# The causal mask of the transposed scores: a GpSimd select in place of a mask matmul, with the value products later in the step

### What does this kernel compute?

```python
scores = jnp.einsum('bqhd,bkhd->bhqk', q, k) * scale
causal = jnp.tril(jnp.ones((S, S), dtype=bool))
scores = jnp.where(causal[None, None], scores, jnp.finfo(scores.dtype).min)
probs = jax.nn.softmax(scores, axis=-1)
attn = jnp.einsum('bhqk,bkhd->bqhd', probs, v).reshape(B, S, NH * HD)
```

### What does the change do?

In causal units the mask matmul behind the transposed scores goes, and with it the constant `mask_kq`. Instead, once ScalarE has exponentiated all four heads of a quad, GpSimd sets the later keys of the diagonal block to zero by one affine select over 128 partitions x 4 heads x 128 queries, in place in `probs`. The products with the values wait for this select, and in causal units they stand behind the fourth tile of their step, no longer behind the second. The transpose of `pv` and the reciprocal follow one step later, after its first and second tile, and the paired transpose one tile later. The GpSimd parts of `end_a` and `end_b` start two steps later in its program. The mask of the scores that the maxima are taken from stays a matmul.

```diff
-PV_AT = 1
-TURN_AT = 2
+PV_AT = (1, 3)
+TURN_AT = ((LEAD + 4, 2), (LEAD + 5, 0))
...
+        def turn_step(j, lag, c):
+
+            return next((found for b, (at, _) in enumerate(TURN_AT)
+                         if (found := group_behind(j, at + lag, c)) and is_b(found[0]) == b), None)
...
 GpSimd
                 for j in steps(c, beside):
-                    if found := group_behind(j, LEAD + NT, c):
+                    if (found := behind(j, LEAD + 1, c)) and is_b(found[0]):
+
+                        cc, e = found
+                        wait(pool, exp_done, cc * TILES + GH * (e + 1))
+                        at = P * (e % NT)
+                        diagonal = probs[:, e % PT_QUADS, :, at:at + P]
+                        nc.gpsimd.affine_select(diagonal, diagonal, [[0, GH], [1, P]], ALU.is_ge, 0.0, base=0,
+                                                channel_multiplier=-1).then_inc(later_zeroed, 1)
+                    if found := turn_step(j, 0, c):
...
-                "end_a": {-2: end_a_bias, 0: end_a},
+                "end_a": {-2: end_a_bias, 2: end_a},
...
-                "end_b": {0: end_b}, "weights": {0: expert_weights}, "weights_2": {0: expert_weights_2}})
+                "end_b": {2: end_b}, "weights": {0: expert_weights}, "weights_2": {0: expert_weights_2}})
...
 VectorE
-                        found = group_behind(j, LEAD + NT, c)
-                        if found and i == TURN_AT:
+                        found = turn_step(j, 0, c)
+                        at = found and TURN_AT[is_b(found[0])][1]
+                        if found and i == at:
...
-                        if found and i == TURN_AT + 1:
+                        if found and i == at + 1:
...
-                        if found and i == TURN_AT and found[1] % 2:
+                        if found and i == (2, 3)[is_b(found[0])] and found[1] % 2:
...
 TensorE
-                                                   stacks(cc)[0][0:ROWS_EXP, h, q0:S], start=True, stop=not is_b(cc))
-                            if is_b(cc):
-                                ins = nc.tensor.matmul(score_k[n % SK_BUFS][:, q0:q0 + P], ident_bf[:], mask_kq[:],
-                                                       start=False, stop=True)
+                                                   stacks(cc)[0][0:ROWS_EXP, h, q0:S], start=True, stop=True)
                             ins.then_inc(exp_ready, 1)
-                        if i == PV_AT and (found := behind(j, LEAD + 1, c)):
+                        if (found := behind(j, LEAD + 1, c)) and i == PV_AT[is_b(found[0])]:
...
-                            wait(pe, exp_done, cc * TILES + GH * (f + 1))
+                            if is_b(cc):
+                                wait(pe, later_zeroed, (cc - B) * QUADS + f + 1)
+                            else:
+                                wait(pe, exp_done, cc * TILES + GH * (f + 1))
```

More of the change, by code:

```diff
@@ L123, in attention_phase @@
         mask_qk = sb("mask_qk", [P, P], BF16)
-        mask_kq = sb("mask_kq", [P, P], BF16)
         cos_q = sb("cos_q", [P, S])
@@ L195, in attention_phase @@
         bd_v = probs[0:GH * HD, 0, 0, 2 * P:4 * P].rearrange("p (i m) -> p i m", i=2)
-        masks = probs[:, 0, 1, 0:2 * P].rearrange("p (i k) -> p i k", i=2)
+        mask_qk_raw = probs[:, 0, 1, 0:P]
         wo_a_raw = probs[0:GH * HD, 1, 0:2, :].rearrange("p a (g n) -> p (a g) n", n=D)
@@ L207, in attention_phase @@
         first_consts = [(ident[:], "ident"), (bd_q, "bd_q"), (bd_k, "bd_k")]
-        fold_consts = [(masks[:, 0, :], "mask_qk"), (masks[:, 1, :], "mask_kq"), (bd_v, "bd_v"), (wo_a_raw, "wo_a")]
+        fold_consts = [(mask_qk_raw, "mask_qk"), (bd_v, "bd_v"), (wo_a_raw, "wo_a")]
         consts = [(gains[:], "gains"), (bias_o[:], "bias_o"), (wo_b[:], "wo_b"),
@@ L258, in attention_phase @@
         exp_ready, exp_done, pv_quads = sem("exp_ready"), sem("exp_done"), sem("pv_quads")
+        later_zeroed = sem("later_zeroed")
         pv_turned, rec_done, scaled, o_paired = sem("pv_turned"), sem("rec_done"), sem("scaled"), sem("o_paired")
@@ L792, in fold_rest @@
                 dve.wait_ge(fold_in, 16 * len(fold_consts))
-                for dst, src in ((ident_bf[:], ident[:]), (mask_qk[:], masks[:, 0, :]), (mask_kq[:], masks[:, 1, :])):
+                for dst, src in ((ident_bf[:], ident[:]), (mask_qk[:], mask_qk_raw)):
                     nc.vector.tensor_copy(dst, src).then_inc(fold_copied, 1)
@@ L1083, in fold_rest @@
                 ins.then_inc(folded, 1)
-                pe.wait_ge(fold_copied, 5)
+                pe.wait_ge(fold_copied, 4)
             reader = [None]
@@ L1593, in constants @@
     return {
-        "ident": np.eye(P, dtype=np.float32), "mask_qk": later, "mask_kq": later.T,
+        "ident": np.eye(P, dtype=np.float32), "mask_qk": later,
         "cos_q": cos.repeat(P // HD, axis=0), "sin_q": sin.repeat(P // HD, axis=0),
```

### Where does the old version spend its time?

How to read it: one execution, slowest core, us unless ns; L and a number is a source line. 1 busy time by engine, 2 the same in 40 slices (tenths; PEclk the granted TensorE clock), 3 DMA queues, 4 the chain that set the end, 5 groups by cost and what they waited for, 6 DMA issues and landing times. The chain is left out here.

```text
span 850.3 us, 13946 instructions
## 1 busy us (share of the span) xinstructions
PE 704.2 (83%) x4696; PEld 420.0 (49%) x4697; DVE 520.0 (61%) x1174; ACT 397.0 (47%) x708; POOL 274.7 (32%) x362
## 2 busy tenths in 40 slices
PE   0376989789989989979988888874199999999992
PEld 0221322323322323544544444533199999999992
DVE  2456887589889987778777775734623333333330
ACT  1223767356656656645555454530334444444430
POOL 3333344122322412312221201201435555555542
PEclk9756999999999999999999998975589999999997
DMA  8699336611820620623845613421013322223321
GB/s 146 217 313 262 129 117 170 180 50 32 241 71 3 182 79 2 181 82 110 234 144 169 169 57 125 153 72 50 13 34 51 50 45 49 47 47 50 50 38 19
DMA packets 48287, 89.91 MB, mean 106 GB/s; under 512 B 9208, under 2 KB 33788, under 8 KB 47072
## 3 DMA queue, kind: packets, MB, share of 16 engines
q1 hardware_dynamic: 34346, 63.66, 26.1%
q0 software_dynamic: 10944, 22.97, 12.6%
q10 hardware_dynamic: 2948, 2.66, 1.2%
HBM read 54.86 MB, written 34.15 MB: 105 GB/s over the span
## 5 line engine op out<-in xcount | busy, mean ns | idle before, releaser
L760 ACT ACTIVATE probs<-score_k 128x512 f32<-128x512 f32 (+3 forms) x512 | 248.0, 515 | 219.4 <-PE score_k L1209 109.9
L1026 DVE TENSOR_REDUCE neg_max<-score_q 128x1 f32<-128x512 f32 (+3 forms) x512 | 280.4, 580 | 91.7 <-PE score_q L1197 50.1
L1209 PE MATMUL score_k<-w 99*128 99x512 bf16 (+3 forms) x384 | 140.2, 365 | 18.6 <-DMA w<-max_rows 15.2
L1193 PE MATMUL score_q<-w 97*128 97x512 bf16 (+3 forms) x384 | 145.0, 380 | 12.4 <-DVE neg_max L1026 12.3
L1437 PE MATMUL up<-h_t,up_weights 128*128 128x128 f32 x1248 | 148.3, 278 | 0.0
L1437 PEld LDWEIGHTS up<-h_t,up_weights 128*128 128x128 f32 x1248 | 145.2, 195 | 0.1
L1193 PEld LDWEIGHTS score_q<-w 97*128 97x128 bf16 x384 | 38.6, 101 | 111.1 <-DVE neg_max L1026 75.5
L1556 DVE TENSOR_TENSOR g_t<-up,silu 128x512 f32<-128x512 f32 x39 | 27.0, 692 | 103.0 <-ACT silu L1474 103.0
L1468 ACT ACTIVATE up_weights<-w 128x2048 f32 x39 | 74.4, 1911 | 14.7 <-issue 10.1
L1381 POOL DMA_INDIRECT out<-y,rows_o x39 | 62.6, 1604 | 49.8 <-DVE y L1562 48.9
L1474 ACT ACTIVATE silu<-up 128x512 f32<-128x512 f32 x39 | 23.3, 597 | 112.7 <-PE up L1437 112.7
(11 more groups left out here) (188 smaller groups left out, 798.2 us busy)
## 6 DMA issues: line engine op xcount, KB each, us to landing
w<-in_w POOLq DMA_DIRECT2D x24, 512.0 KB, 5.1
w<-ka_d SPq DMA_DIRECT2D x3, 1536.0 KB, 12.3
w<-qa_d SPq DMA_DIRECT2D x3, 1536.0 KB, 11.9
x<-in_x SPq DMA_DIRECT2D x8, 512.0 KB, 7.1
ka_d<-w SPq DMA_DIRECT2D x4, 768.0 KB, 3.6
qa_d<-w SPq DMA_DIRECT2D x8, 384.0 KB, 5.8
qb_d<-w SPq DMA_DIRECT2D x8, 384.0 KB, 3.3
w<-qb_d SPq DMA_DIRECT2D x2, 1536.0 KB
```

Source lines behind the costliest of these rows:

```text
L760: nc.scalar.activation(probs[:, e % PT_QUADS, i, q0:S], score_k[n % SK_BUFS][:, q0:S], ACT.Exp, scale=SCALE[is_b(cc)]).then_inc(exp_done, 1)
L1026: nc.vector.tensor_reduce(neg_max[:, g, h * NT + i:h * NT + i + 1], score_q[n % SQ_BUFS][:, 0:width], AX.X, ALU.max, negate=True).then_inc ...
L1193: ins = nc.tensor.matmul(score_q[n % SQ_BUFS][:, 0:width], stacks(c)[0][0:ROWS_MAX, j, i * P:(i + 1) * P], stacks(c)[1][0:ROWS_MAX, kv(c, ...
L1209: ins = nc.tensor.matmul(score_k[n % SK_BUFS][:, q0:S], stacks(cc)[1][0:ROWS_EXP, kv(cc, h), kt * P:(kt + 1) * P], stacks(cc)[0][0:ROWS_EX ...
```

### How fast was the old version?

| | |
|---|---|
| median of 3 runs | 850.65 us (849.51 to 850.7) |
| the profiled execution | 852.12 us, span 850.3 us |
| TensorE matmul busy | 704.2 us (83%) |
| VectorE busy | 520.0 us (61%) |
| ScalarE busy | 397.0 us (47%) |
| GpSimd busy | 274.7 us (32%) |
| 450 to 500 us (causal units): TensorE, VectorE, ScalarE, GpSimd busy | 43.51, 37.86, 25.83, 6.80 us |
| granted TensorE clock, 450 to 500 us | 1.00 |

### Faster or slower?

Change in run time: +1.8%.

| | before | after |
|---|---|---|
| median | 850.67 us (849.51 to 854.66, 4 runs) | 864.93 us (863.36 to 868.37, 4 runs) |
| ratio to before | | 1.0185, 95% interval 1.0156 to 1.0213 |
| the profiled execution | 852.12 us, span 850.3 us | 865.06 us, span 863.3 us |
| GpSimd busy | 274.7 us | 316.1 us |
| GpSimd scales the first, fifth and last causal group at | 356.96, 417.68, 568.16 us | 358.72, 429.23, 581.24 us |

The kernel became 14 us slower. The last row tells where: of the 13 us by which the last group is late, 11.6 us are there when the second causal unit scales its first group; 1.8 us of them are there at the first group already, and the scaling has also moved to a later place in the program. From there on gains and losses are about even.

What follows compares the result with a forecast made beforehand. No engine was taken as saturated: TensorE and VectorE handing score banks to each other set the step. 850.65 - 7 (mask matmuls gone) + 2 (late selects) gave about 845.5 us; predicted 845 us, range 838 to 851.

Steps and rivals of the forecast that it cites:

- the opposite case: Causal units: select near 2 us or held back, products stall TensorE 0.3 us in 64 steps; about 856 us; slower: chance 0.17.
- three or four such places at about 0.5 us ... cost about 2 us: Late selects where GpSimd is in small statistics operations or waits for VectorE, plus one select in the last drain: 2 us.
- the 14 us that TensorE gets back: Causal units: 256 mask matmuls behind the transposed scores removed, 0.055 us each between starts, 14 us of TensorE time.
- I count about half as kept: 7 us: Of TensorE's 14 us, 7 us reach the end, because faster steps lengthen its weight loads' waits.
- the two waits that the prediction named: TensorE's weight loads waiting for VectorE's maxima (29.9 us) and for row maxima by DMA (8.8 us), both expected to lengthen.
- a step to spare: The later transpose of the products has one step before its bank is needed again; no gain or cost given.
- The step is set by engines handing banks to each other: Causal units: TensorE and VectorE hand over score banks and wait in turn, setting a step of about 3.4 us.
- the 57 us of their records: Mask matmul records last 223 ns each, but the matmuls overlap, so TensorE gets back 14 us, not 57.
- the forecast 0.7 to 1.3: Each of 64 selects of 128x512 on GpSimd was estimated at 0.7 to 1.3 us, 45 to 85 us in all.

### Why was the prediction wrong?

**Main cause.** The change cost 14 us because the products with the values wait for a GpSimd select that comes late. With the select on tiles of its own, in the same places and of the same length, but the products not waiting for it, the kernel takes 851.5 us against 864.9 us; without any select 850.0 us. In the trace after the change TensorE waits 12.7 us for it, in eight places, the longest 3.44 us.

**Direction.** The prediction said faster, 845 us (838 to 851); measured were 864.9 us. It named the opposite case, a select held back behind GpSimd's other waits, but as 0.3 us in each of 64 steps; it came as eight waits of 0.7 to 3.4 us, and in the other steps the select was in time.

**The step that failed: "three or four such places at about 0.5 us ... cost about 2 us".** The prediction named GpSimd's statistics chain and a wait for VectorE as what holds a select back, but gave no ground for the 0.5 us. What counts is how long its program stands in front of the select: the waits were eight, 12.7 us in all, and four of them, 8.2 us, follow such a chain. In the longest case the quad's exponentials were done at 363.6 us, GpSimd was idle from 360.0 us, and the select began at 369.7 us: 6.08 us of waiting for VectorE's statistics and 3.6 us of chain stood ahead of it. The trace before had shown it, in GpSimd's timeline: it waited 9.37 us for VectorE ahead of the same chain, and 8 to 10 us ahead of those of the next three units.

```profile
366.95 0.23 POOL L577 TENSOR_SCALAR sc<-mv 128x4 f32<-128x4 f32 x1 [9.37 <-DVE mv L815]
```

An engine that is busy 6.8 of 50 us had room, but it wasn't free when it was needed. With the chains one step later in GpSimd's program the waits fell from 12.7 to 5.0 us (in a profile of 852.9 us, the fastest of four runs) and the median by 6.0 us to 858.9 us.

**The second step: of the 14 us that TensorE gets back, "I count about half as kept: 7 us".** Nothing was kept. Taking the mask matmuls away made the kernel 5.7 us slower without the select (844.3 to 850.0 us) and 4.7 us slower with it (860.2 to 864.9 us). The 0.055 us for each were sized rightly, but without the select TensorE's weight loads wait 13.4 us longer: 4.3 us for VectorE and 3.0 us for the DMA, the two waits that the prediction named, and 6.1 us for ScalarE, which it left out. And TensorE spends more of the causal units at the clock of 0.50: 44 us against 20.5 us in the two profiles without the select, 45.2 against 29.8 with it. The prediction had no term for the clock. The runs as a whole point the same way: without the select the clock granted over the whole launch has a mean of 0.933 with the mask matmuls (8 runs) and 0.913 without them (10 runs); with the select it is 0.92 and 0.91 (4 runs each), a difference within their scatter. That the clock takes part in the loss is supported by putting 256 matmuls of the same shape in another place, where nothing uses what they compute: 847.1 us instead of 850.0, and 29.5 us at 0.50. It isn't shown: the intervals of these two kernels touch, and the added matmuls also made the waits of the weight loads 12.3 us shorter, so clock and waits changed together. The times at 0.50 come from single profiles, and with the chains moved, though without mask matmuls, a profile had 30.3 us. How the 5.7 us divide between clock and waits stays open.

**The stall and the clock.** TensorE stands idle from 367 to 370 us at the wait of 3.44 us; its clock is granted at 0.92 and then, for about 6 us, at 0.50. The Trainium skill, on the page "TensorE: Matmul & The Clock Gate", section "A second HAM failure mode: psum-queue depth-cycling", tells of a kernel in which short idle times of TensorE between groups of matmuls made its clock fall and rise again, at the cost of throughput. In this stretch the trace agrees, with those 6 us at 0.50 behind the idle time. But the 45.2 us at 0.50 in the causal units, against 13.7 us before the change, are not the select's: with the select left out a profile still had 44.0 us, and with the products not waiting for it 37.2 us. Taking the wait of 12.7 us away was worth 13 to 15 us, so what the stalls cost beyond their length is not clear of the noise. With the mask matmuls kept, the select cost 15.9 us for 11.8 us of waits, and the time at 0.50 rose from 20.5 to 29.8 us; there a price beyond the waits is likely.

**What was missed on the other side: the placement.** The prediction gave the later place of products and transpose no gain, only "a step to spare". Alone the placement (products, transpose and statistics chains later, no select, the mask matmuls kept) gave 844.3 us against 850.5, 0.9928 (0.9904 to 0.9952). That this lies near the forecast of 845 us is a coincidence. The weight loads ahead of the transposed maxima wait 1.3 us in place of 9.4 us for VectorE; whether this wait carries the gain was not tested.

**What was right.** The step is set by engines handing banks to each other, the mask matmuls occupy TensorE by 14 us and not by the 57 us of their records, and the select's length, measured at 0.66 us, just under the forecast 0.7 to 1.3, did no harm by itself. In 56 of the 64 steps the trace shows no wait of TensorE for the select.

### What carries over to other kernels?

An engine with little busy time is not a free engine: before work on a path that others wait for goes to it, read in its timeline what stands ahead in its program and whom that waits for, and put what waits long behind the new work. Work taken from the fullest engine is worth nothing where that engine then waits for its partners, and here the clock was lower as well; look at the granted clock of the stretch before counting it as a gain. A change of several parts is measured part by part: one part of this one, the placement, was a gain of 6 us hidden under a loss of 20.

### What did the runs show of the hardware?

A matmul of 64 columns among those of 128 was far dearer than its length. Its weight load waited 0.21 us behind the matmul ahead (45.1 us in 187 such waits), where loads of 128 columns overlap it; 256 of them, as long in stream as the mask matmuls, made the kernel 28.9 us slower (850.0 to 878.9 us), while 256 of full width, in another place and bank, cost nothing (847.1 us). Loads of 32 columns behind loads of 128 waited alike in the kernel before, 10.1 us in 46 waits.

The select of 128x512 took 0.66 us, as long as GpSimd's multiply of two inputs over half as many elements (0.65 us).
